# Eight-core GRU: past input cast to f16 on its way in, f16 past chain, contiguous pieces, another order of input sums, and an end without GpSimd reductions

## The chip, the cores and the metric

One Trainium2 chip, 8 cores on two dies (cores 0 to 3 and 4 to 7). All cores run the same program on different data and don't talk to each other. The metric is the device time of the slowest core in microseconds (us).

## The reference

A GRU over 2048 time steps, batch 2, width 512, residual to its input. Every fourth state passes through one more tanh layer before it goes on:

```
z = sigmoid([x_t, h] @ Wz + bz);  r = sigmoid([x_t, h] @ Wr + br)
h_cand = tanh([x_t, r * h] @ Wh + bh)
h_new  = (1 - z) * h + z * h_cand
h_next = where(prop, tanh(h_new @ Wp + bp), h_new)    # prop: every 4th step but the last
out = x + h_new                                       # for every t
```

## The kernel before

Four cores share one batch row; each owns 512 time steps. The recurrence is cut into short runs that start from a guess some steps early and forget it on the way, so that many runs go side by side as columns of one matmul. A core has 65 **own** columns (runs whose outputs it writes) and 64 **past** columns (coarser runs over what came before its share, which only check that the guesses were forgotten). Both are advanced through the same 32 steps `n`, of which 4 to 31 run as the loop; `n % 4 == 0` begins with the extra tanh layer (`own_pass`, `past_pass`).

Numbers are kept as scaled f16 pairs: a high half and a low half (`w_hi`, `w_lo`, `x_hi`, `x_lo`, `h_hi`, `h_lo`, `rh_hi`, `rh_lo`). Own sums use the high halves alone up to step 14 and from step `FULL_FROM = 15` the products hi*hi, lo*hi and hi*lo. Past sums use high halves throughout.

The program of a core has these parts:

- **Input sums.** 24 units (gate R, Z or C; first or second half of the time phases; output block m of 4). A unit is 12 matmuls of 272 columns (`x_unit`: four hi*hi at L958, four hi*lo at L961, four lo*hi at L964) into one of three PSUM banks in turn; ScalarE (even units, L406) and VectorE (odd units, L573) add the bias and move the bank to `x_sums` (`keep`). Meanwhile weights arrive in a ring of five slots, ScalarE rounds a block to its high half (L400), and VectorE makes the low half of it in two operations (`split_w`, L562). For the first block and the own input this is done in pieces (L464, L568, L468, L603).
- **Past input.** Four pieces land in the same ring as f32; GpSimd multiplies each by 512 and rounds it to f16 (L361, `past_hi`). `fill(n, g)` adds a step's past input into the past bank (16 matmuls).
- **Steps.** TensorE runs, for each step, `own_gate` R and Z, `own_candidate`, `past_gate` R and Z, `past_candidate` and three fills, in an order written by hand that lets the one chain cover the other's wait. ScalarE takes the gates and writes the next step's seeds into PSUM; VectorE makes r*h, the new state and its halves; the past state's kept part is GpSimd's (`past_keep`) up to step 14.
- **Range checks.** Twenty reductions (`peak`, L617) find the largest magnitude of each f16 piece: 5 of them among the input sums, 15 one to a step from step 15.
- **End.** GpSimd adds x to the last states (L390, L392), reduces the peaks over all partitions (L386) ahead of the last two outputs, and sums the count of passed checks over all partitions (L394). VectorE compares it (L808); every engine then loads the verdict and branches: a slow serial loop would run if a check had failed.

Order is set by each engine's own instruction list and by semaphores. In PSUM names below, `own_bank` and `past_bank` hold gate sums and `spare` the sums of the extra layer. Matmuls of the steps all stand under L851, so that they are told apart by their operands.

Of the kernel before, what the change touches and what calls it, by code (L numbers as in the profile page):

```python
# [22 lines left out]
ReduceOp = bass.bass_isa.ReduceOp  # L23
# [30 lines left out]
WIDE = PASTS + 1  # L54
assert START < PAST_WARM and FULL_FROM > START
# [16 lines left out]
for place in range(SHARERS):  # L72
# [5 lines left out]
    else:  # L78
        for column in range(PASTS):
# [5 lines left out]
PAST_BEGINS = {n: [(c - OWN, place) for c, place in all_ if c >= OWN] for n, all_ in BEGINS.items()}  # L85

# [20 lines left out]
PEAK_STEPS = list(range(FULL_FROM, LAST - 1))  # L107
PAST_PEAKS = [n for n in PEAK_STEPS if n % PROP != PROP - 1][:PAST_PIECES]
assert len(PEAK_STEPS) == PEAKS - 1 - EARLY_PEAKS

SEAMS = COLS
CHECKS = KT * SEAMS + PEAKS + W_PIECES + OWN_PIECES


def gru_kernel(nc, x_own_in, x_past_in, x_seq_in, w_in, vecs_in, marks_in, out):
    ctx = ExitStack()
    with ctx:  # L117
# [6 lines left out]
        def sem(name):  # L124
# [11 lines left out]
        x_own = sb("x_own", [P, OWN_LEN, KT, OWN_BLOCKS])  # L136
        x_parts = sb("x_parts", [P, 2, OWN_LEN, KT, OWN_BLOCKS], F16)
# [3 lines left out]
        past_sums = (x_parts[:].rearrange("p h t k c -> p (h t k c)").bitcast(F32)[:, 0:2 * kept_steps * KT * PASTS]  # L141
                     .rearrange("p (g n m c) -> p g n m c", g=2, n=kept_steps, m=KT))
        past_hi = sb("past_hi", [P, PAST_LEN, KT, PAST_BLOCKS], F16)
# [5 lines left out]
        bias_seed = sb("bias_seed", [P, len(GATES) + 1, KT])  # L149
# [6 lines left out]
        h_hi, h_lo, rh_hi, rh_lo = [sb(n, [P, KT, OWN], F16) for n in ("h_hi", "h_lo", "rh_hi", "rh_lo")]  # L156
# [5 lines left out]
        past_r, past_z, past_cand, past_prop, past_kept, past_taken = [  # L162
            sb(n, [P, KT, PASTS]) for n in ("past_r", "past_z", "past_cand", "past_prop", "past_kept", "past_taken")]

        past_zh = sb("past_zh", [P, KT, PASTS])
        next_own, next_past = sb("next_own", [P, KT, OWN]), sb("next_past", [P, KT, PASTS])
# [931 lines left out]
```

## Time and profile before

| | |
|---|---|
| median of three runs | 265.03 us (263.78 to 266.54) |
| the profiled execution | 263.07 us |
| its span on the slowest core (core 6) | 261.3 us |
| TensorE matmul busy | 229.3 us (88%), 6277 matmuls |
| VectorE, ScalarE, GpSimd busy | 197.0, 152.1, 49.5 us |
| moved by DMA | 13.71 MB |

The time around the span is 1.8 us. Spans of the cores lie between 259.3 and 261.3 us, so that any core can stand for the others. A busy share is an average over stages with different limits; the rows below are cut by stage.

### The profile page before, as it was taken

To read this page: it belongs to the slowest core of one execution; us is meant where nothing else is said; L and a number is where in the kernel's file an instruction comes from. 1 tells how busy PE (TensorE), PEld (TensorE's weight loads), DVE (VectorE), ACT (ScalarE), POOL (GpSimd) and SP (SyncE) were. 2 spreads that over 40 slices of the span, in tenths; PEclk is the share of its full clock that TensorE was granted. 3 is DMA by queue.
4 is the path that set the end of the run, shared out by engine and by line. 5 is a ranking of instruction groups with operands and counts; after the bars stand their busy time and mean duration, and the time that the engine had idled before them with its cause. 6 is when DMAs were issued, how large, how long until landed. Compare 5 with 4: busy or idle time off the path is not lost.

```text
span 261.3 us, 13962 instructions; the slowest of 8 cores (259.3 to 261.3 us)
## 1 busy us (share of the span) xinstructions
PE 229.3 (88%) x6277; PEld 218.4 (84%) x6277; DVE 197.0 (75%) x424; ACT 152.1 (58%) x384; POOL 49.5 (19%) x52
## 2 busy tenths in 40 slices
PE   1489999499999999999999999999999998999700
PEld 0268788399999999999999999999999998999700
DVE  2448999958888888877788878877777777887720
ACT  3455762149879768854756547656476554865300
POOL 0002309902422332220000000000122220220320
PEclk9999999959999999999999999999999999999955
DMA  5999895000000000000000000000000002000010
GB/s 99 236 298 343 309 339 179 0 3 6 3 5 3 5 4 5 6 3 5 5 3 6 5 3 5 5 3 5 8 3 5 5 3 88 3 5 6 3 82 3
DMA packets 5388, 13.71 MB, mean 52 GB/s; under 512 B 464, under 2 KB 3664, under 8 KB 4560
## 3 DMA queue, kind: packets, MB, share of 16 engines
q1 hardware_dynamic: 5040, 12.72, 15.3%
q8 instruction: 51, 0.84, 1.2%
q10 hardware_dynamic: 288, 0.08, 0.2%
q14 instruction: 9, 0.07, 0.1%
HBM read 11.73 MB, written 1.06 MB: 49 GB/s over the span
## 4 chain that ended last, share of the span: by engine, by line
PE 71%; DVE 11%; issue 5%; DMA 3%; POOLq 2%; SPq 2%; ACT 2%; POOL 1%; DVEq 0%; ACTq 0%
PE own_bank L851 37%; PE past_bank L851 29%; DVE w_store L562 5%; PE spare L851 4%; DMA x_own<-x_own_in 3%; DVE peaks L617 3%; POOLq L117 2%; SPq L327 2%; DVE x_sums L573 1%; POOL y_part L390 1%; POOL y L392 1%; PE own_bank L958 1%; PE own_bank L964 1%; PE own_bank L961 1%; ACT spare L430 0%
## 5 line engine op out<-in xcount | busy, mean ns | idle before, releaser
L851 PE MATMUL own_bank<-h_hi,w_store 128*128 128x65 f16 x1440 | 54.5, 195 | 1.8 <-DVE h_hi L678 0.9
L851 PE MATMUL past_bank<-past_hi,w_store 128*128 128x64 f16 (+1 forms) x1248 | 51.9, 195 | 0.7 <-issue 0.7
L851 PEld LDWEIGHTS own_bank<-h_hi,w_store 128*128 128x128 f16 x1440 | 49.4, 98 | 2.8 <-issue 2.5
L851 PEld LDWEIGHTS past_bank<-past_hi,w_store 128*128 128x128 f16 x1248 | 44.8, 99 | 1.0 <-issue 0.9
L455 ACT ACTIVATE own_bank<-x_sums 128x260 f32<-128x260 f32 x84 | 32.2, 391 | 7.5 <-DVE x_sums L573 5.6
L851 PE MATMUL past_bank<-past_h,w_store 128*128 128x64 f16 x896 | 34.4, 194 | 0.0
L851 PEld LDWEIGHTS past_bank<-past_h,w_store 128*128 128x128 f16 x896 | 29.8, 98 | 0.3
L851 PE MATMUL own_bank<-rh_hi,w_store 128*128 128x65 f16 x720 | 27.3, 194 | 0.4 <-DVE rh_hi L627 0.2
L851 PEld LDWEIGHTS own_bank<-rh_hi,w_store 128*128 128x128 f16 x720 | 24.6, 98 | 0.9 <-issue 0.7
L643 DVE SCALAR_TENSOR_TENSOR taken<-cand,z_gate 128x260 f32<-128x260 f32 x28 | 12.0, 430 | 17.6 <-ACT cand L411 17.1
L361 POOL TENSOR_SCALAR past_hi<-ring 128x1560 f16<-128x1560 f32 x4 | 17.2, 4317 | 34.4 <-DMA ring<-x_past_in 34.4
L958 PE MATMUL own_bank<-x_parts,w_store 128*128 128x272 f16 x96 | 16.2, 291 | 8.5 <-ACT x_parts L468 7.1
L851 PE MATMUL own_bank<-h_lo,w_store 128*128 128x65 f16 x544 | 22.8, 193 | 0.0
L562 DVE SCALAR_TENSOR_TENSOR w_store<-ring,w_store 128x1024 f16<-128x1024 f32 x12 | 22.2, 1865 | 0.0
L411 ACT ACTIVATE cand<-own_bank 128x260 f32<-128x260 f32 x28 | 10.7, 384 | 19.6 <-PE own_bank L851 19.6
L411 ACT ACTIVATE r_gate<-own_bank 128x260 f32<-128x260 f32 x28 | 10.8, 386 | 18.6 <-PE own_bank L851 17.5
L425 ACT ACTIVATE past_bank<-bias_seed 128x256 f32<-128x256 f32 x53 | 20.5, 387 | 1.7
L851 PEld LDWEIGHTS own_bank<-h_lo,w_store 128*128 128x128 f16 x544 | 19.5, 97 | 0.0
L958 PEld LDWEIGHTS own_bank<-x_parts,w_store 128*128 128x128 f16 x96 | 9.0, 100 | 12.0 <-issue 6.3
L851 PE MATMUL past_bank<-past_rh,w_store 128*128 128x64 f16 x448 | 17.8, 194 | 0.0
L617 DVE TENSOR_REDUCE peaks<-w_store 128x1 f32<-128x1024 f16 x14 | 16.9, 1208 | 0.0
L390 POOL TENSOR_SCALAR y_part<-hist 128x260 f32<-128x260 f32 x8 | 8.5, 1064 | 42.6 <-DVE hist L653 35.4
(95 smaller groups left out, 393.7 us busy)
## 6 DMA issues: line engine op xcount, KB each, us to landing
ring<-w_in SPq DMA_DIRECT2D x6, 1024.0 KB, 11.0
ring<-x_past_in SPq DMA_DIRECT2D x4, 780.0 KB, 7.6
out<-y SPq DMA_DIRECT2D x2, 520.0 KB, 3.1
ring<-w_in SPq DMA_DIRECT2D x4, 256.0 KB, 8.1
x_own<-x_own_in SPq DMA_DIRECT2D x2, 272.0 KB, 7.4
x_own<-x_own_in SPq DMA_DIRECT2D x1, 544.0 KB, 8.8
marks<-marks_in ACTq DMA_DIRECT2D x1, 69.5 KB, 6.4
vecs<-vecs_in ACTq DMA_DIRECT2D x1, 10.0 KB, 3.3
```

The lines of the kernel that those rows point to most:

```text
L117: with ctx:
L327: sp.dma_start(staged(0)[:, :, m * P:(m + 1) * P], w_in[:, 0, :, m * P:(m + 1) * P]).then_inc(w_first_loaded[m], 16)
L361: nc.gpsimd.tensor_scalar(past_hi[:, n * PAST_FOLD:(n + 1) * PAST_FOLD], staged(i), X_SCALE, None, ALU.mult).then_inc(past_hi_ready, 1)
L390: nc.gpsimd.tensor_scalar(y_part[:], hist[n % 2][:], 1.0 / X_SCALE, None, ALU.mult).then_inc(y_part_ready, 1)
L411: nc.scalar.activation(dst[:], own_sums[g], func, scale=1.0 / SUM_SCALE).then_inc(own_done[g], 1)
L425: nc.scalar.activation(*past_seed(n + 1, g), ACT.Copy).then_inc(past_seeded[g], 1)
L455: nc.scalar.activation(own_sums[g], x_sums[:, g, phase, :, first:first + OWN], ACT.Copy).then_inc(seeded[g], 1)
L562: nc.vector.scalar_tensor_tensor(w_lo[:, b, some], staged(arrival("w", b))[:, some], W_SCALE, w_hi[:, b, some], ALU.mult, ALU.subtract).th ...
L617: nc.vector.tensor_reduce(peaks[:, i:i + 1], src, axes, ALU.max, apply_absolute_value=True).then_inc(peak_ready, 1)
L643: nc.vector.scalar_tensor_tensor(taken[:], cand[:], X_SCALE, z_gate[:], ALU.mult, ALU.mult).then_inc(taken_ready, 1)
L851: return nc.tensor.matmul(dst, weights, v, start=False, stop=True, skip_group_check=True)
L958: nc.tensor.matmul(x_banks[u % 3], w_hi[:, g, k, outs], x_hi[:, phases, k, :], start=k == 0, stop=False, skip_group_check=True)
```

## The change

- **Layouts.** Weight blocks lie as (output block m, input block k), so that a part of the first block and a piece of the own input are one contiguous run per partition (2048 and 2176 bytes) where they were four runs of 512 and 544. The f16 states `h_hi`, `h_lo`, `rh_hi`, `rh_lo` get rows of 96 elements (192 bytes) for their 65 columns where rows stood 65 elements (130 bytes) apart; the past input gets rows of 72 (144 bytes) where it had 65.
- **Past input.** GpSimd issues four DMAs that write f16 straight into `past_x`, after weight blocks 1, 5, 6 and 6 have landed. The ring and SP's queue hold weights alone; the checks' table `marks` moves from ScalarE's queue to SP's, behind block 1.
- **Past chain.** Gates, state and its intermediate tiles are f16 and the state is unscaled; ScalarE's tanh writes the passed past state itself, without VectorE's multiplication.
- **Order.** Units go R, R, Z, C (first halves), the fills of step 3, then second halves of Z and C; the extra layer ahead of step 4 stands before the last two units. In a unit the lo*hi products come before the hi*lo ones. VectorE rounds the first x piece, ScalarE the others. The five early peaks go to steps from 15 on, two to a step at steps 17, 18, 21, 22 and 25.
- **End.** VectorE writes the last output in one operation, GpSimd reduces nothing: matmuls with a tile of ones sum the checks over the partitions, and VectorE's comparisons count as they go.

The core of the diff:

```diff
+ROW, PAST_ROW = 96, 72
+PAST_AFTER = [1, 5, 6, 6]
+PEAK_STEPS = sorted([*range(FULL_FROM, LAST - 1), *(n for n in range(FULL_FROM, LAST - 5) if n % PROP in (1, 2))])
...
-        past_hi = sb("past_hi", [P, PAST_LEN, KT, PAST_BLOCKS], F16)
+        past_x = sb("past_x", [P, PAST_LEN, KT, PAST_ROW], F16)
-        h_hi, h_lo, rh_hi, rh_lo = [sb(n, [P, KT, OWN], F16) for n in ("h_hi", "h_lo", "rh_hi", "rh_lo")]
+        h_hi, h_lo, rh_hi, rh_lo = [sb(n, [P, KT, ROW], F16)[:, :, 0:OWN] for n in ("h_hi", "h_lo", "rh_hi", "rh_lo")]
...
-        UNITS = [(g, part, m) for g in GATES for part in range(OWN_PARTS) for m in range(KT)]
+        UNITS = [(g, part, m) for g, part in ((R, EARLY), (R, LATE), (Z, EARLY), (C, EARLY), (Z, LATE), (C, LATE)) for m in range(KT)]
+        FIRST_GATE_UNITS = UNITS.index((Z, LATE, 0))
+        FIRST_PASS_UNITS = len(UNITS) - 2
...
             for n in range(PAST_PARTS):
-                i = arrival("past", n)
-                pool.wait_ge(loaded[i], 16)
-                nc.gpsimd.tensor_scalar(past_hi[:, n * PAST_FOLD:(n + 1) * PAST_FOLD], staged(i), X_SCALE, None, ALU.mult).then_inc(past_hi_ready, 1)
+                pool.wait_ge(w_loaded[PAST_AFTER[n] - 1], 16)
+                some = slice(n * PAST_FOLD, (n + 1) * PAST_FOLD)
+                pool.dma_start(past_x[:, some], x_past_in[:, some]).then_inc(past_loaded[n], 16)
...
-                if n == LAST - 1:
-                    pool.wait_ge(peak_ready, PEAKS)
-                    nc.gpsimd.partition_all_reduce(peaks_all[:], peaks[:], P, ReduceOp.max).then_inc(peaks_all_ready, 1)
...
-            pool.wait_ge(passed_ready, 1)
-            nc.gpsimd.partition_all_reduce(n_passed_all[:], n_passed[:], P, ReduceOp.add).then_inc(passed_all_ready, 1)
...
-            def past_passed(q):
-                passed(1, past_prop, past_all_summed, past_done, q)
+            def past_passed(q):
+                n = (q + 1) * PROP
+                ready = past_done[PR] if n in PAST_BEGINS or n == STEPS else past_h_ready
+                act.wait_ge(past_all_summed[PR], q + 1)
+                nc.scalar.activation(past_h[:], p_sums[1], ACT.Tanh, scale=1.0 / W_SCALE).then_inc(ready, 1)
...
-                nc.vector.scalar_tensor_tensor(past_taken[:], past_cand[:], X_SCALE, past_z[:], ALU.mult, ALU.mult).then_inc(past_taken_ready, 1)
+                nc.vector.tensor_tensor(past_taken[:], past_cand[:], past_z[:], ALU.mult).then_inc(past_taken_ready, 1)
...
             past_new_state(LAST)
+            nc.vector.scalar_tensor_tensor(y[:, OWN_LEN - 1], hist[LAST % 2][:], 1.0 / X_SCALE, x_at(LAST),
+                                           ALU.mult, ALU.add).then_inc(last_y_ready, 1)
...
+            for i in range(3):
+                last = nc.tensor.matmul(n_all, ones[:], n_passed[:, i:i + 1], start=i == 0, stop=i == 2, skip_group_check=True)
+            last.then_inc(passed_all_ready, 1)
```

Where it moves instructions, the engines' lists show. On **TensorE**, the passage from the input sums to step 4: each row of 272 columns is four matmuls of a unit, `spare` rows are the extra layer ahead of step 4, `past_hi` rows are fills. Before:

```order
L958 MATMUL own_bank<-x_parts,w_store 128x272 x4
L961 MATMUL own_bank<-x_parts,w_store 128x272 x4
L964 MATMUL own_bank<-x_parts,w_store 128x272 x4
L851 MATMUL spare<-h_hi,w_store 128x65 x16
L851 MATMUL past_bank<-past_hi,w_store 128x65 x32
L851 MATMUL own_bank<-h_hi,w_store 128x65 x32
L851 MATMUL spare<-past_h,w_store 128x64 x16
L851 MATMUL own_bank<-rh_hi,w_store 128x65 x16
L851 MATMUL past_bank<-past_hi,w_store 128x64 x16
```

and now:

```order
L878 MATMUL spare<-h_hi,w_store 128x65 x16
L878 MATMUL spare<-past_h,w_store 128x64 x16
L983 MATMUL own_bank<-x_parts,w_store 128x272 x4
L986 MATMUL own_bank<-x_parts,w_store 128x272 x4
L989 MATMUL own_bank<-x_parts,w_store 128x272 x4
L983 MATMUL own_bank<-x_parts,w_store 128x272 x4
L986 MATMUL own_bank<-x_parts,w_store 128x272 x4
L989 MATMUL own_bank<-x_parts,w_store 128x272 x4
L878 MATMUL past_bank<-past_x,w_store 128x65 x32
L878 MATMUL own_bank<-h_hi,w_store 128x65 x32
L878 MATMUL own_bank<-rh_hi,w_store 128x65 x16
L878 MATMUL past_bank<-past_x,w_store 128x64 x16
```

Both parts of the extra layer moved ahead of the last two units, so that two units stand between them and the gates that need their result.

On **VectorE**, the stretch up to the first state (`h_hi<-cand,z_gate`); `w_store<-ring` rows are halves of a weight split, `x_sums` rows are `keep`, `peaks` rows are range checks. Before:

```order
L562 SCALAR_TENSOR_TENSOR w_store<-ring,w_store 128x1024
L617 TENSOR_REDUCE peaks<-w_store 128x1
L573 TENSOR_SCALAR x_sums<-own_bank,bias_seed 128x4x68
L562 SCALAR_TENSOR_TENSOR w_store<-ring,w_store 128x1024
L705 COPY past_bank<-bias_seed 128x260
L573 TENSOR_SCALAR x_sums<-own_bank,bias_seed 128x4x68
L562 SCALAR_TENSOR_TENSOR w_store<-ring,w_store 128x1024
L663 SCALAR_TENSOR_TENSOR h_hi<-cand,z_gate 128x260
L664 SCALAR_TENSOR_TENSOR hist<-cand,z_gate 128x260
```

and now:

```order
L587 TENSOR_SCALAR x_sums<-own_bank,bias_seed 128x4x68
L681 SCALAR_TENSOR_TENSOR h_hi<-cand,z_gate 128x4x65
L682 SCALAR_TENSOR_TENSOR hist<-cand,z_gate 128x260
L687 TENSOR_TENSOR past_h<-past_cand,past_z 128x256
L723 COPY past_bank<-past_bias_seed 128x260
L723 COPY past_bank<-past_bias_seed 128x4x64
L587 TENSOR_SCALAR x_sums<-own_bank,bias_seed 128x4x68
L577 SCALAR_TENSOR_TENSOR w_store<-ring,w_store 128x1024 x2
```

The first state moved ahead of the last weight split, and the peaks left this stretch.

On **VectorE** at the end, from the last own state on (`r_gate` to `checks` rows compare the ends of runs). Before:

```order
L715 TENSOR_TENSOR past_h<-past_taken,past_kept 128x256
L797 SCALAR_TENSOR_TENSOR r_gate<-prop,next_own 128x260
L799 TENSOR_TENSOR z_gate<-r_gate 128x260
L797 SCALAR_TENSOR_TENSOR past_r<-past_prop,next_past 128x256
L799 TENSOR_TENSOR past_z<-past_r 128x256
L802 TENSOR_TENSOR checks<-z_gate,most_sq 128x260
L802 TENSOR_TENSOR checks<-past_z,most_sq 128x256
L806 TENSOR_REDUCE n_passed<-checks 128x1
L808 TENSOR_SCALAR again<-n_passed_all 128x1
```

and now:

```order
L733 TENSOR_TENSOR past_h<-past_taken,past_kept 128x256
L805 SCALAR_TENSOR_TENSOR y<-hist,x_own 128x260
L810 TENSOR_SCALAR checks<-peaks 128x21
L812 TENSOR_SCALAR checks<-own_bank 128x16
L815 TENSOR_REDUCE n_passed<-checks 128x1
L827 SCALAR_TENSOR_TENSOR r_gate<-prop,next_own 128x260
L829 TENSOR_TENSOR z_gate<-r_gate 128x260
L831 SCALAR_TENSOR_TENSOR checks,n_passed<-z_gate,most_sq 128x260
L825 TENSOR_TENSOR past_r<-past_h,next_past 128x256
L829 TENSOR_TENSOR past_z<-past_r 128x256
L831 SCALAR_TENSOR_TENSOR checks,n_passed<-past_z,most_sq 128x256
L835 TENSOR_SCALAR again<-own_bank 128x1
```

The last output came in ahead of the comparisons, and the count over 553 checks and GpSimd's sum between it and `again` are gone from the tail.

## Rows read from the trace of the kernel before

**Rows 1.** The page's part 2: clock and bytes in 40 equal slices.

```profile
PEclk9999999959999999999999999999999999999955
GB/s 99 236 298 343 309 339 179 0 3 6 3 5 3 5 4 5 6 3 5 5 3 6 5 3 5 5 3 5 8 3 5 5 3 88 3 5 6 3 82 3
```

**Rows 2.** Core 6 by stage: stretch, its us, each engine's busy time, PEclk, DMA.

```profile
8.70:48.40 39.70, 36.98 (x320) 29.23 (x320) 33.82 (x42) 22.02 (x29) 13.61 (x4) 1.00 0.82 267
...
58.60:110.50 51.90, 50.67 (x1556) 49.23 (x1553) 44.48 (x113) 42.08 (x123) 14.56 (x22) 1.00 0.02 4
110.50:244.30 133.80, 132.17 (x4234) 131.42 (x4231) 104.69 (x241) 81.14 (x218) 13.43 (x17) 1.00 0.03 8
```

**Rows 3.** Timeline of the start: first roundings and the first input matmuls.

```profile
4.74 0.63 ACT L464 ACTIVATE w_store<-ring 128x512 f16<-128x512 f32 x1 [1.48 <-DMA ring<-w_in]
...
7.92 0.66 ACT L468 ACTIVATE x_parts<-x_own 128x544 f16<-128x544 f32 x1 [2.55 <-DMA x_own<-x_own_in]
...
8.72 0.61 PE L958 MATMUL own_bank<-x_parts,w_store 128*128 128x272 f16 x2 [5.83 <-ACT x_parts L468]
```

**Rows 4.** The page's part 6: DMA issues, KB each, us to landing.

```profile
ring<-x_past_in SPq DMA_DIRECT2D x4, 780.0 KB, 7.6
out<-y SPq DMA_DIRECT2D x2, 520.0 KB, 3.1
```

**Rows 5.** Timeline: the first matmuls of two successive input units.

```profile
20.29 0.62 PE L958 MATMUL own_bank<-x_parts,w_store 128*128 128x272 f16 x4
...
21.68 0.62 PE L958 MATMUL own_bank<-x_parts,w_store 128*128 128x272 f16 x4
```

**Rows 6.** Timeline, 38 to 59 us: casts, weight splits, first step.

```profile
38.45 1.21 DVE L562 SCALAR_TENSOR_TENSOR w_store<-ring,w_store 128x1024 f16<-128x1024 f32 x1
...
39.17 12.83 POOL L361 TENSOR_SCALAR past_hi<-ring 128x1560 f16<-128x1560 f32 x3 [10.49 <-DMA ring<-x_past_in]
...
48.66 3.50 DVE L562 SCALAR_TENSOR_TENSOR w_store<-ring,w_store 128x1024 f16<-128x1024 f32 x1
...
52.64 1.04 PE L851 MATMUL spare<-h_hi,w_store 128*128 128x65 f16 x16 [4.27 <-DVE h_hi L663]
...
58.66 0.65 PE L851 MATMUL past_bank<-past_hi,w_store 128*128 128x64 f16 x16
```

**Rows 7.** Timeline of TensorE's weight loads, one per matmul, in a step past 15.

```profile
129.21 0.54 PEld L851 LDWEIGHTS past_bank<-past_rh,w_store 128*128 128x128 f16 x16
129.68 1.07 PEld L851 LDWEIGHTS own_bank<-h_hi,w_store 128*128 128x128 f16 x32
130.68 0.57 PEld L851 LDWEIGHTS own_bank<-h_lo,w_store 128*128 128x128 f16 x16
131.19 0.57 PEld L851 LDWEIGHTS past_bank<-past_hi,w_store 128*128 128x128 f16 x16
131.69 1.07 PEld L851 LDWEIGHTS own_bank<-rh_hi,w_store 128*128 128x128 f16 x32
```

**Rows 8.** Groups of instructions: count, busy us, mean ns, idle before.

```profile
L851 PEld LDWEIGHTS own_bank<-h_hi,w_store 128*128 128x128 f16 x1440 | 49.4, 98 | 2.8 <-issue 2.5
L851 PEld LDWEIGHTS past_bank<-past_hi,w_store 128*128 128x128 f16 x1248 | 44.8, 99 | 1.0 <-issue 0.9
...
L690 DVE TENSOR_TENSOR past_rh<-past_r,past_h 128x256 f16<-128x256 f32 x28 | 12.9, 462 | 0.0
...
L617 DVE TENSOR_REDUCE peaks<-w_store 128x1 f32<-128x1024 f16 x14 | 16.9, 1208 | 0.0
```

**Rows 9.** Timeline of the end.

```profile
246.47 0.63 PE L851 MATMUL spare<-past_h,w_store 128*128 128x64 f16 x16 [0.50 <-DVE past_h L715]
...
250.05 0.34 SPq L344 DMA_DIRECT2D out<-y  x1
255.95 0.40 POOL L394 PARTITION_ALL_REDUCE n_passed_all<-n_passed  x1 [5.93 <-issue]
256.39 0.15 DVE L808 TENSOR_SCALAR again<-n_passed_all 128x1 int32<-128x1 f32 x1 [6.15 <-POOL n_passed_all L394]
```

More of the change, by code:

```diff
@@ L483, in seed_first @@
             def seed_first(g):
+                units_of_gate = [u for u, (gate_of, _, _) in enumerate(UNITS) if gate_of == g]
                 for j in range(len(x_banks)):
-                    act.wait_ge(x_kept[j], kept_to(len(UNITS) - 1, j))
+                    act.wait_ge(x_kept[j], kept_to(len(UNITS) - 1 if j == g else units_of_gate[-1], j))
                 seed(START + 1, g)
+            split_first(0)
+            split_x(1)
+            for m in range(1, KT):
+                split_first(m)
+            act.wait_ge(bias_ready, 2)
+            keep(0)
+            split_x(2)
             act.wait_ge(banks_opened, 1)
@@ L491, in _ @@
                 seed_pass(j)
-            after = {2: 1, 4: 2, 8: 3, 10: 4, 12: 5, 14: 6}
-            for u in range(0, len(UNITS), 2):
+            after = {2: 1, 4: 2, 10: 3, 12: 4, 14: 5, 18: 6}
+            for u in range(2, len(UNITS), 2):
+                if u == FIRST_PASS_UNITS:
+                    own_passed(0)
+                    past_passed(0)
                 keep(u)
@@ L573, in keep, with begin @@
                 nc.vector.tensor_scalar(kept_sums(u), x_banks[u % 3], bias_seed[:, g, m:m + 1], None, ALU.add).then_inc(x_kept[u % 3], 1)
-            begins_done = [0]
-            def begin(state, column, place):
+            def begin(state, column, place, ready):
                 one = state[:, :, column:column + 1]
@@ L775, in _ @@
                     past_keep(n)
-                if n in PAST_PEAKS:
-                    dve.wait_ge(past_hi_ready, PAST_PARTS)
-                    peak(OWN_PIECES + W_PIECES + PAST_PEAKS.index(n))
-                elif n in PEAK_STEPS:
+                for _ in range(PEAK_STEPS.count(n)):
+                    if peaks_sought >= PEAKS - 1 - PAST_PIECES:
+                        dve.wait_ge(past_loaded[peaks_sought - (PEAKS - 1 - PAST_PIECES)], 16)
                     peak(peaks_sought)
                     peaks_sought += 1
-            dve.wait_ge(peaks_all_ready, 1)
@@ L798, in _ @@
+            for i, (done, passes, state, scale, following, gap, gap_sq, s0, s1) in enumerate(ends):
+                dve.wait_ge(done[PR], passes)
+                if scale == 1.0:
+                    nc.vector.tensor_tensor(gap[:], state[:], following[:], ALU.subtract).then_inc(check_step, 1)
+                else:
+                    nc.vector.scalar_tensor_tensor(gap[:], state[:], scale, following[:], ALU.mult, ALU.subtract).then_inc(check_step, 1)
                 dve.wait_ge(check_step, 2 * i + 1)
@@ L907, in fill @@
                     for k in range(KT):
-                        last = product(wide_sums[g][:, m, 0:columns], w_hi[:, g, k, m * P:(m + 1) * P],
-                                       past_hi[:, phase, k, first:first + columns])
+                        last = product(wide_sums[g][:, m, 0:columns], w_hi[:, g, m, k],
+                                       past_x[:, phase, k, first:first + columns])
                 if n == START:
```

371 lines of the change are left out of this document (192 added, 179 removed).

## The prediction, made before the changed kernel ran

> **What bounds the kernel now.** I read the page's slices first, then a table of stages, then the timelines of the stages' seams. The slices [rows 1] show the TensorE clock at the full level everywhere but in slice 9 (about 52 to 58 us) and at the end, and input traffic over the first seven. The stages [rows 2] show TensorE busy 36.98 of 39.70 us in the input sums, 50.67 of 51.90 us in the steps to 14 and 132.17 of 133.80 us in the steps from 15; VectorE is busy 104.69 us (78%) of that last stage. So inside the stages only fewer or shorter matmuls help, and beside them three seams are left: the start (first input matmul at 8.72 us [rows 3]), the passage between input sums and step 4 (48.4 to 58.6 us), and the end after 246.5 us [rows 9].
>
> In the passage [rows 6] one sees why TensorE stood: the first matmul after the sums waited 4.27 us for `h_hi`, which VectorE wrote only after a weight split of 3.50 us. The same split took 1.21 us at 38.45 us. What differed is GpSimd, whose three casts run from 39.17 to 52.0 us. After the wait the granted clock is the lower of its two levels, 1.2 GHz for 2.4: 16 matmuls took 1.04 us at 52.64 us, and half as long later.
>
> **The change part by part.**
>
> *Start and passage, one term, up to the fill for step 4's candidate (58.66 us now [rows 6]).* The first weight piece is used at 4.74 us, the first x piece only at 7.92 us [rows 3], though asked for directly behind it; it arrives in 544-byte runs beside pieces asked for later. Now it is one run per partition. At the best slice's 343 GB/s [rows 1] its 278 KB (2176 bytes by 128) take 0.8 us. I take it to be there with the weight piece, and the first matmul one rounding (0.66 us [rows 3]) later: 4.74 + 0.66 = 5.4 us. If half of today's lag between the two stays, it is 7.0 us; if the weight piece gains too, 4.9 us.
>
> A unit takes 1.39 us (21.68 - 20.29 [rows 5]); 20.29 us is the start of the seventh, so that the first six took 11.57 us, 3.2 more than 6 x 1.39. I keep 2.4 of that excess (bounds 1.5 and 3.2), as weights now come sooner. All 24 units: 33.4 + 2.4, end at 41.2 us if nothing else interrupts. Between them stand 32 fills and the 32 matmuls of the extra layer, 2.0 us at the full clock (0.50 per 16 [rows 7]): 43.2 us. Then 32 fills, 32 gate matmuls, r_gate to `rh_hi` and 16 candidate matmuls: 1.0 + 1.0 + 0.5 us, with a wait of about 0.5 that today's half clock hides in part: 46.2 us. Against 58.66 this is **-12.5 us**.
>
> What this costs at nothing and why: the four DMAs that GpSimd issues are waits and issues on an engine with nothing else to do until the first `past_keep`; SP's queue loses four transfers and gains `marks`, so weight blocks don't stand behind the past. The casts are gone, so VectorE's splits should stay near 1.21 us [rows 6]; five peaks leave this stretch. The first state now comes before the last split in VectorE's list, and two units (2.8 us) cover extra layer to gates. If that cover is too short, the wait would be about one chain of tanh, mark and rounding, about 1 us. VectorE was busy 33.82 us in 39.70 [rows 2]; five peaks of 1.21 us [rows 8] go, and with them what the casts stretched, which leaves at most 27.8 us for a stretch of 36. Bounds of the term: -9.5 (x at 7.0, the whole excess, 0.6 of waits) and -14.
>
> *Matmuls of the steps.* Timelines of the weight loads [rows 7] give the pitch from one group's start to the next: 16 on `past_rh` 0.47 us, 32 on `h_hi` 1.00, 16 on `h_lo` 0.51, 16 fills 0.50. That is 29.4, 31.25, 31.9 and 31.25 ns each. The fill and the `past_rh` matmul both have 64 columns in these steps; what differs is the row they read, 130 bytes apart against 128. My reading is that a row which begins in the middle of a 16- or 32-byte piece that the row before ended in costs something. With rows of 192 and 144 bytes none does. If all fall to 29.4: hi (1440 on `h_hi` [rows 8] and 928 on `rh_hi`, 2368 in all) x 1.85 = 4.4; lo (896) x 2.5 = 2.2; fills (1248 [rows 8]) x 1.85 = 2.3; together 8.9 us. The own sums have 65 columns to 64, which row and pitch together hide; 29.4 is the favourable end. Of 8.9 about 0.25 lies before 46.2 us and is in the term above, and about 0.5 I give back for a peak that now stands ahead of a step's bare extra layer. **-8.2 us**; if only fills gain, -2.3 + 0.5; if nothing, +0.5.
>
> That shorter matmuls shorten the time needs TensorE to stay the bound: steps 5 to 14 had 1.23 us without a matmul in 51.90 [rows 2], steps from 15 on 1.63 in 133.80. VectorE's 78% there become 104.69 + 5 x 1.21 in about 127 us, 87%, less what f16 tiles save. In a step with two peaks VectorE has about 104.69/17 = 6.2 us + 1.2 = 7.4 against a step of TensorE of 127/17 = 7.5 us. Even, then; I count 0 (to +1.5).
>
> *f16 in the past chain.* The `past_rh` product took 462 ns with an f32 operand, 28 times [rows 8]. No row has the f16 form; it and its like could cost what they do or a good part less. They lie beside TensorE's work: nothing in the sum, to -1.2 if all waits of steps 5 to 14 (1.23 us) go with them.
>
> *GpSimd's `past_keep`* works on f16 now; it lies beside other work before and after: 0.
>
> *End.* Today `again` stands at 256.39 us behind GpSimd's sum, which started at 255.95 with nothing but GpSimd's own work in the 5.93 us before it [rows 9]. Without it: the last past matmuls end at about 247.1 (246.47 + 0.63 [rows 9]), tanh 0.4, three passes of VectorE at 0.46 [rows 8], a handful of short matmuls and the comparison 0.15, with semaphores between: 249.7 us against 256.54, **-6.9 us**. The last output, which VectorE writes at about 247 us and SP issues then rather than at 250.05, lands 3.1 us after its issue [rows 4], at about 250, level with the verdict. Bounds: -5.5 if that landing comes a us later, -7.2. The 4.8 us from the verdict to the span's end stay.
>
> **Sum.** 263.07 - 12.5 - 8.2 - 6.9 = 235.5 us for an execution like the profiled one. The median of the runs lies 2.0 us above that: 237.4, rounded to **237 us**.
>
> **The rivals.**
>
> *R1, pitch unchanged.* If the 2 ns are not the row's distance but the 65th column or the weights' place, the second term is about +0.5. For it: own matmuls do have a column more. Against it: fills have 64 and still take 31.25 ns. Time: 237 + 8 = 245 us.
>
> *R2, the past input comes too late for its first fills.* Its DMA now is GpSimd's. [Rows 6] show a VectorE operation tripled beside GpSimd's work, so the two do hinder each other, and VectorE was busy 85% of the input sums [rows 2]. The first fills stand behind 16 units: at 5.4 + 2.4 + 16 x 1.39 = 30 us. If the first piece, or a later one at its step, is late enough that TensorE stands for 6 us and the clock falls as now, 9 us go: 246 us. Against it: the first piece is asked for when block 1 has landed, behind 3.2 MB in all, 9.3 us at 343 GB/s [rows 1] and some 3 to begin; it then has 17 us, and 780 KB took 7.6 us to land [rows 4].
>
> The Trainium skill ("SBUF — State Buffer", section "SBUF: two separate sides") speaks for this rival: a DMA from GpSimd's queue has its descriptors written by GpSimd, which a VectorE operation can lock out of a shared port. It says this blocks until the operation ends, not for good; by that rule the loss would be a few operations of 1.21 us, which the 17 us absorb. No row of before has a DMA of this kind.
>
> *R3, VectorE becomes the bound in the steps with two peaks.* At 7.4 us to 7.5 a fifth more work in the list would do: 5 steps x 0.6 us = 3 us, 240 us. For it: 87% on average and hard dependencies in each step. Against it: the f16 operations.
>
> *R4, slower than before.* A DMA that changes type may move in small pieces. The first fills stand between the units in TensorE's list, so that everything behind them waits: each us that piece 0 lands after 30 us costs one. It decides when the piece lands after about 58 us (30 + 28), some 45 us after it was asked for; that is 17 GB/s read for 780 KB where 343 were reached [rows 1]. With three more pieces behind it the time would then be 270 us or more. Nothing in the trace speaks for so slow a transfer, but no row excludes it.
>
> **How the numbers follow.** Forecast (all three terms within their bounds, 233 to 241): 0.62. R1: 0.13, 245. R2: 0.12, 246. R3: 0.10, 240. R4: 0.03. The forecast is the likeliest. The range takes in R1 to R3, up to 247 us, and down to 232, where the first term reaches -14 and the f16 operations and the pitch give all they can. One per cent (2.7 us) is about what a measurement tells from no change; only R4 ends above 262.4, with hardly room between: faster 0.96, same 0.01, slower 0.03.
>
> **What the profile after would show.** First input matmul at about 5.4 us; no lower clock level in the slices around 40 to 50; fill of step 4's candidate at about 46; no wait of several us ahead of the extra layer. Groups of 16 fills, `h_lo` and `rh_hi` 0.47 us apart in the weight loads, 32 on `h_hi` 0.94. The steps from 15 on in about 127 us, with no wait for VectorE above 0.5 us in steps 17, 18, 21, 22, 25. The verdict within 3 us of the last past matmul, and the landing of the last output with it. I would be wrong if TensorE waits for `past_x`, if pitches stand at 31 ns, or if VectorE's peaks show as what released the matmuls.

## The result, and the profile after

The changed kernel takes 245.39 us (244.56 to 245.85, 4 runs) against 264.88 us for the kernel before in the same set; ratio 0.9256 (95% interval 0.9199 to 0.9312). A second set gave 0.9288 (0.9261 to 0.9315). It is 19 us faster; the forecast was 237 us, so that some 8 us of the expected 28 didn't come.

The profiled execution has a span of 243.9 us on its slowest core, core 1 (before: core 6; spans now 239.8 to 243.9). The slices, to be laid beside [rows 1]:

```profile
PEclk9999999999999999999999999999999999999996
...
GB/s 158 276 330 291 316 179 123 26 4 5 3 5 3 7 3 5 4 5 3 5 3 7 3 5 3 5 5 3 7 7 3 5 3 65 31 3 5 4 75 20
```

The lower clock level around 55 us is gone. The stages of core 1, beside [rows 2] (stretch, its length, busy time of TensorE, weight load, VectorE, ScalarE, GpSimd, clock, DMA share, GB/s): input sums, passage, steps to 14, steps from 15.

```profile
5.38:46.40 41.02, 38.25 (x352) 31.01 (x353) 28.27 (x49) 23.33 (x33) 2.35 (x4) 1.00 0.89 231
46.40:49.60 3.20, 2.58 (x82) 2.48 (x80) 1.19 (x3) 1.91 (x6) 0.00 (x0) 1.00 0.00 0
49.60:100.05 50.45, 48.79 (x1558) 47.55 (x1555) 39.95 (x110) 41.25 (x121) 14.39 (x22) 1.00 0.02 4
100.05:233.90 133.85, 130.18 (x4228) 128.59 (x4225) 101.81 (x243) 80.77 (x218) 14.59 (x18) 1.00 0.03 8
```

The last stage lasts as long on this core as on core 6 before (133.85 us to 133.80), with TensorE busy 2 us less: the time saved on matmuls stands there as waits. Since cores differ by up to 4 us, the account below takes the median of the eight cores of each profiled execution. Its marks are starts read from the timelines: of the candidates of steps 4, 15 and 31, of the last matmul of the last past pass, and of `again`; the last column is from `again` to the end.

| us, medians of 8 cores | to step 4 | 4 to 15 | 15 to 31 | 31 to last pass | to `again` | to the end |
|---|---|---|---|---|---|---|
| before | 57.0 | 56.6 | 126.2 | 6.3 | 9.2 | 4.6 |
| changed | 48.2 | 55.5 | 125.4 | 5.5 | 2.8 | 4.8 |
| changed, second set | 48.3 | 55.6 | 124.7 | 5.5 | 2.8 | 4.7 |

So -8.9 us to step 4, -2.7 in the steps, -6.3 at the end (differences taken before rounding). Together they are 17.8 us, where the medians of the runs differ by 19.5: the profiled execution before (263.07 us) was a short one, the one now (245.77 us) a long one.

*Start.* The timeline of core 1, beside [rows 3]:

```profile
5.38 0.61 PE L983 MATMUL own_bank<-x_parts,w_store 128*128 128x272 f16 x2 [2.90 <-DVE x_parts L615]
...
8.05 0.66 ACT L479 ACTIVATE x_parts<-x_own 128x544 f16<-128x544 f32 x1 [3.45 <-DMA x_own<-x_own_in]
...
8.77 0.63 PE L983 MATMUL own_bank<-x_parts,w_store 128*128 128x272 f16 x2 [2.77 <-ACT x_parts L479]
```

The first matmul stands where it was forecast, 5.38 us. But after two matmuls TensorE waits 2.77 us for the second x piece, which landed at 8.0 us. Core 1 is the extreme; the median wait of the eight cores is 1.85 us. Two stretches of the DMA of that core, at 4 to 9 us and at 12 to 17 us, show how much slower data came at first:

```profile
DMA packets 530, 1.05 MB, mean 211 GB/s; under 512 B 54, under 2 KB 54, under 8 KB 530
...
DMA packets 369, 1.70 MB, mean 341 GB/s; under 512 B 40, under 2 KB 168, under 8 KB 172
```

The other cores have 183 to 220 GB/s in the first stretch and 321 to 342 in the second. The rate is not the whole reason: at 211 GB/s the piece's 278 KB take 1.3 us, and on the eight cores it landed 1.8 to 3.3 us after the first.

*Passage.* TensorE's timeline on core 1, beside [rows 6]: the first fills, the extra layer, step 4.

```profile
33.39 1.11 PE L878 MATMUL past_bank<-past_x,w_store 128*128 128x64 f16 x32
34.33 0.63 PE L983 MATMUL own_bank<-x_parts,w_store 128*128 128x272 f16 x4
...
42.67 0.65 PE L878 MATMUL spare<-h_hi,w_store 128*128 128x65 f16 x16
...
46.41 1.14 PE L878 MATMUL past_bank<-past_x,w_store 128*128 128x65 f16 x32
47.38 1.13 PE L878 MATMUL own_bank<-h_hi,w_store 128*128 128x65 f16 x32
49.13 0.65 PE L878 MATMUL own_bank<-rh_hi,w_store 128*128 128x65 f16 x16 [0.62 <-DVE rh_hi L645]
49.62 0.64 PE L878 MATMUL past_bank<-past_x,w_store 128*128 128x64 f16 x16
```

No bracket names `past_x` or the extra layer: nothing waits for the past input, and TensorE has enough other work while the extra layer's result is made. Only `rh_hi` is waited for, 0.62 us.

*Steps.* Weight loads of one step, beside [rows 7]:

```profile
128.83 0.54 PEld L878 LDWEIGHTS past_bank<-past_x,w_store 128*128 128x128 f16 x16
129.30 1.04 PEld L878 LDWEIGHTS own_bank<-rh_hi,w_store 128*128 128x128 f16 x32
130.28 0.55 PEld L878 LDWEIGHTS own_bank<-rh_lo,w_store 128*128 128x128 f16 x16
130.76 0.54 PEld L878 LDWEIGHTS past_bank<-past_x,w_store 128*128 128x128 f16 x16
```

Fills went from 0.50 to 0.47 us a group, own matmuls from 1.00 to 0.98 (or 0.97) for 32 and from 0.51 to 0.48: 30.4 ns each, not 29.4. And two waits on TensorE that are longer than before or new:

```profile
103.73 0.37 PE L878 MATMUL own_bank<-h_hi,w_store 128*128 128x65 f16 x7 [0.81 <-issue]
...
207.05 1.13 PE L878 MATMUL own_bank<-h_hi,w_store 128*128 128x65 f16 x32 [1.42 <-DVE h_hi L696]
```

The second is the wait ahead of step 28's gates behind a range check. Before it was this, on core 6:

```profile
217.11 1.16 PE L851 MATMUL own_bank<-h_hi,w_store 128*128 128x65 f16 x32 [0.92 <-DVE h_hi L678]
```

The first stops TensorE in the middle of a group, with nothing that releases it. Such stops stand at a few places of the program that are the same on all cores, multiples of some 125 matmuls apart, and end 1.2 to 1.6 us after a packet of this row of the page's part 3 has landed (51 packets for 6281 matmuls: one in 123):

```profile
q8 instruction: 51, 0.84, 1.4%
```

Added up over those places (gaps over 70 ns) they are 1.3 us a core before (median; 0.5 to 2.1) and 3.0 us now (1.0 to 4.3), most of it between steps 7 and 17.

*End,* beside [rows 9]:

```profile
235.90 0.34 SPq L362 DMA_DIRECT2D out<-y  x1
...
236.29 0.38 ACT L453 ACTIVATE past_h<-spare 128x256 f16<-128x256 f32 x1 [0.28 <-PE spare L878]
...
238.62 0.23 PE L1037 MATMUL own_bank<-n_passed,ones 128*128 128x1 f16 x3 [2.37 <-DVE checks L831]
238.89 0.16 DVE L835 TENSOR_SCALAR again<-own_bank 128x1 int32<-128x1 f32 x1 [0.32 <-PE own_bank L1037]
```

### The profile page after: what moved, and what is told of

Read it like the earlier page. It is cut to its first block, busy times and chain, and to the rows that moved or that the text cites. A ratio compares the mean times of both kernels' runs of the same rounds, so it can differ in the third digit from the quotient of the medians.

```text
span 243.9 us, 13950 instructions; the slowest of 8 cores (239.8 to 243.9 us)
## 1 busy us (share of the span) xinstructions
PE 223.6 (92%) x6281; PEld 212.5 (87%) x6281; DVE 176.7 (72%) x424; ACT 150.7 (62%) x383; POOL 31.5 (13%) x48
## 4 chain that ended last, share of the span: by engine, by line
PE 83%; DVE 7%; issue 3%; DMA 3%; ACT 2%; SPq 0%; DVEq 0%
PE own_bank L878 38%; PE past_bank L878 26%; PE own_bank L989 5%; PE own_bank L986 5%; PE own_bank L983 5%; PE spare L878 4%; DMA x_own<-x_own_in 3%; DVE h_hi L667 2%; DVE taken L661 1%; ACT cand L422 1%; DVE peaks L635 1%; DVE rh_hi L645 1%; ACT r_gate L422 0%; DVE checks L831 0%; DVE past_kept L716 0%
## 5 line engine op out<-in xcount | busy, mean ns | idle before, releaser
L878 PE MATMUL own_bank<-h_hi,w_store 128*128 128x65 f16 x1440 | 53.1, 193 | 3.7 <-DVE h_hi L696 1.4
L878 PEld LDWEIGHTS own_bank<-h_hi,w_store 128*128 128x128 f16 x1440 | 47.6, 97 | 5.2 <-issue 5.0
L878 PE MATMUL past_bank<-past_x,w_store 128*128 128x64 f16 (+1 forms) x1248 | 49.6, 194 | 0.6 <-issue 0.6
L878 PEld LDWEIGHTS past_bank<-past_x,w_store 128*128 128x128 f16 x1248 | 42.4, 98 | 1.1 <-issue 0.9
L878 PE MATMUL own_bank<-rh_hi,w_store 128*128 128x65 f16 x720 | 26.6, 193 | 1.2 <-DVE rh_hi L645 0.9
L878 PEld LDWEIGHTS own_bank<-rh_hi,w_store 128*128 128x128 f16 x720 | 23.9, 97 | 1.8 <-issue 1.6
L422 ACT ACTIVATE cand<-own_bank 128x260 f32<-128x260 f32 x28 | 10.8, 384 | 19.5 <-PE own_bank L878 19.5
L878 PE MATMUL own_bank<-h_lo,w_store 128*128 128x65 f16 x544 | 22.0, 193 | 0.0
L436 ACT ACTIVATE past_bank<-past_bias_seed 128x256 f32<-128x256 f32 x53 | 20.5, 387 | 1.7
L983 PE MATMUL own_bank<-x_parts,w_store 128*128 128x272 f16 x96 | 16.3, 293 | 5.7 <-DVE x_parts L615 2.9
L422 ACT ACTIVATE z_gate<-own_bank 128x260 f32<-128x260 f32 x28 | 10.7, 381 | 9.3 <-PE own_bank L878 9.3
L989 PE MATMUL own_bank<-x_parts,w_store 128*128 128x272 f16 x96 | 16.0, 292 | 0.0
L986 PE MATMUL own_bank<-x_parts,w_store 128*128 128x272 f16 x96 | 16.0, 292 | 0.0
```

Source lines behind the costliest of these rows:

```text
L422: nc.scalar.activation(dst[:], own_sums[g], func, scale=1.0 / SUM_SCALE).then_inc(own_done[g], 1)
L436: nc.scalar.activation(*past_seed(n + 1, g), ACT.Copy).then_inc(past_seeded[g], 1)
L878: return nc.tensor.matmul(dst, weights, v, start=False, stop=True, skip_group_check=True)
L983: nc.tensor.matmul(x_banks[u % 3], w_hi[:, g, m, k], x_hi[:, part, k], start=k == 0, stop=False, skip_group_check=True)
L986: nc.tensor.matmul(x_banks[u % 3], w_lo[:, g, m, k], x_hi[:, part, k], start=False, stop=False, skip_group_check=True)
L989: last = nc.tensor.matmul(x_banks[u % 3], w_hi[:, g, m, k], x_lo[:, part, k], start=False, stop=k == KT - 1, skip_group_check=True)
```

## The experiments

Each kernel is the changed one with one edit. Ratios are to the kernel before, run beside it; stage times are medians of the eight cores, as in the table.

**What rows the matmuls read.** Two kernels:

```diff
-ROW, PAST_ROW = 96, 72
+ROW, PAST_ROW = 65, 65      # and 65, 72 in the second
```

> The changed kernel with rows of 130 bytes again for the own f16 states and the past input. It tells what the wider rows are worth. In the changed kernel a group of 32 own matmuls stands 0.97 us from the next and 16 fills 0.47; before it was 1.00 and 0.50. Theory A (the rows set the pitch, and part of the gain was lost again to waits that appear when TensorE is faster, among them stops at fixed places of its program some 125 matmuls apart): 1.00 and 0.50 come back, raw 5.8 us, but the stops shrink again, so the time is only 2 to 4 us longer, 247.5 to 249.5. Theory B (the added waits come from the rest of the change, not from the pace): the pitch comes back and the waits stay, 5 to 6 us longer, 250.5 to 251.5. Theory C (the pitch has another cause): no change, 245.4.

> The changed kernel with rows of 130 bytes for the four own f16 states alone; the past input keeps its 144. It splits the run with both: theory A (each tensor's own row sets its own matmuls' pitch) expects 32 own matmuls 1.00 us apart, fills still 0.47, raw 3.5 us, in time 1 to 2.5 us longer (246.4 to 248); if the fills' pitch depended on the matmuls around them, fills would be at 0.50 too.

Weight loads of the second, `own65`:

```profile
127.11 1.06 PEld L878 LDWEIGHTS own_bank<-h_hi,w_store 128*128 128x128 f16 x32
128.10 0.57 PEld L878 LDWEIGHTS own_bank<-h_lo,w_store 128*128 128x128 f16 x16
128.61 0.54 PEld L878 LDWEIGHTS past_bank<-past_x,w_store 128*128 128x128 f16 x16
129.08 1.07 PEld L878 LDWEIGHTS own_bank<-rh_hi,w_store 128*128 128x128 f16 x32
```

and of the first, `rows65`:

```profile
128.91 1.06 PEld L878 LDWEIGHTS own_bank<-rh_hi,w_store 128*128 128x128 f16 x32
129.90 0.57 PEld L878 LDWEIGHTS own_bank<-rh_lo,w_store 128*128 128x128 f16 x16
130.41 0.56 PEld L878 LDWEIGHTS past_bank<-past_x,w_store 128*128 128x128 f16 x16
130.90 0.54 PEld L878 LDWEIGHTS past_bank<-past_h,w_store 128*128 128x128 f16 x16
```

Each tensor's own row sets the pitch of its own matmuls: own groups of 32 are back at 0.99 to 1.00 us in both, fills at 0.49 to 0.50 only where their rows are 130 bytes. In time: `rows65` 248.48 us, 0.9367 (0.9343 to 0.9392); `own65` 247.38 us, 0.9347 (0.9326 to 0.9369), so that the wide rows are worth 2 to 3 us of raw 5.8 (2368 x 0.9 + 896 x 1.5 + 1248 x 1.85 ns). That is theory A's size. The stops fell to 1.3 us in `rows65`, the size of before, but stayed at 2.8 us in `own65`, so a slower pace lessens them, and not in proportion (one profiled execution each). The waits of TensorE for other engines between step 4 and the last pass (distances of over 70 ns to a matmul that waits for a semaphore, less 30 ns, medians) are 5.7 us in `rows65` for 7.4 in the changed kernel and 7.3 in its second set. So of the raw 5.8 us some 1.7 go into longer stops and 1.7 into longer waits, and 2.4 are left, which is what the times show.

**The past chain in f16.** The six past tiles in f32:

```diff
-            sb(n, [P, KT, PASTS], F16) for n in ("past_r", "past_z", ...)]
+            sb(n, [P, KT, PASTS]) for n in ("past_r", "past_z", ...)]
```

> The changed kernel with the past chain's gates, candidate, taken, kept and product tiles in f32 (the state and the reset state stay f16). VectorE's past operations go from about 0.29 to 0.43 us each. The prediction counted f16 there at nothing (0 to -1.2 us). Theory A (they lie beside TensorE's work): within 0.5 us of the changed kernel. Theory B (at the new pace VectorE's list is tight in each step): 1 us or more longer, as waits ahead of candidates and of the past's gates.

247.93 us, 0.9349 (0.9319 to 0.9378): about 2 us longer. Steps 4 to 15 took 56.5 us for 55.5, 15 to 31 125.9 for 124.7 and 125.4, the last pass 0.4 and the way to `again` 0.3 more. In size that is theory B: what was counted at nothing is worth 2 us. Its reason is borne out only in part: the waits of TensorE for other engines, counted as above, are 8.1 us, 0.7 to 0.8 more. In this one execution the stops grew as well, by 1 to 2 us by the same reckoning of gaps; whether the f32 tiles bring that about stays open.

**Range checks.** Step 27 without one, first with two long ones in step 26 (`no27`), then with the long ones in steps 16, 20, 24, 28 (`peaks_quads`):

```diff
-PEAK_STEPS = sorted([*range(FULL_FROM, LAST - 1), *(n for n in range(FULL_FROM, LAST - 5) if n % PROP in (1, 2))])
+PEAK_STEPS = sorted([*(n for n in range(FULL_FROM, LAST - 1) if n != 27), *(n for n in range(FULL_FROM, LAST - 4) if n % PROP in (1, 2))])
+# peaks_quads also: the four past pieces are taken at steps 16, 20, 24, 28
```

> The changed kernel without a range check in step 27; step 26 has two instead. The wait ahead of the gates of step 28 is 1.58 us in the changed kernel, where VectorE still reduces a past piece (1.76 us) when ScalarE has the extra layer's tanh done. Theory A (the check is what holds the state back): the wait falls to 0.7 to 0.8 us, time 244.3 to 244.8. Theory B (a step with two checks has no room left at this end of the list): the gain comes back as a wait in step 26 or 27, 245.4 or more.

> The changed kernel without a range check in step 27, as in the run without it, but with the four long checks of past pieces (1.76 us) in steps 16, 20, 24 and 28, which are a third longer than the others, and the short ones (1.21 us) doubled in step 26. In the run without a check in 27 the wait ahead of step 28 fell from 1.58 to 0.86 us and came back as 1.19 us ahead of step 27's candidate, behind two long checks. Theory A (room decides: two short checks fit in step 26, a long one in a long step): 0.86 and at most 0.3 us, 0.5 to 0.8 us shorter than the changed kernel. Theory B (any check at the end of the list is on the path): no gain.

TensorE in `no27` (candidate of step 27, gates of step 28):

```profile
198.30 1.13 PE L878 MATMUL own_bank<-rh_hi,w_store 128*128 128x65 f16 x32 [1.02 <-DVE rh_hi L645]
...
204.47 0.70 PE L878 MATMUL own_bank<-h_hi,w_store 128*128 128x65 f16 x18 [0.69 <-DVE h_hi L696]
```

and in `peaks_quads`:

```profile
198.29 1.13 PE L881 MATMUL own_bank<-rh_hi,w_store 128*128 128x65 f16 x32
...
204.45 0.74 PE L881 MATMUL own_bank<-h_hi,w_store 128*128 128x65 f16 x19 [0.69 <-DVE h_hi L699]
```

A bracket counts idle time after the modelled end of the matmul before; the expectations' 1.58, 0.86 and 1.19 us are distances between starts, less 30 ns. `no27` moved the wait (246.10 us, 0.9285, 0.9258 to 0.9312: no gain). In `peaks_quads` the one ahead of step 27's candidate is gone and the shorter one ahead of step 28 stays: steps 15 to 31 in 123.8 us, 245.15 us, 0.9234 (0.9207 to 0.9261). It has the lowest ratio here, by about 1 us, but its interval overlaps the changed kernel's, so that a gain in time is not shown.

**What made the gap in the passage.** The changed kernel alone as control (`after_again`); with three GpSimd casts beside VectorE (`casts`); with the extra layer behind all units (`passlast`); with both.

```diff
+            for n in range(3):
+                nc.gpsimd.tensor_scalar(cast_to[:, n], x_flat[:, 0:1560], X_SCALE, None, ALU.mult)
...  # passlast: ScalarE's and VectorE's part of the extra layer moves behind the units too
-        FIRST_PASS_UNITS = len(UNITS) - 2
+        FIRST_PASS_UNITS = len(UNITS)
```

> The changed kernel itself, unedited, beside the three others of this set, as what they are compared with: 245 to 246.

> The changed kernel with three GpSimd casts of 1560 elements a partition from f32 to f16 put back behind GpSimd's last DMA issue, from the own input into a tile that nobody reads: the load beside VectorE that the kernel before had, in the stretch of the last units, first state and extra layer, with nobody waiting for the casts themselves. Theory A (the casts made VectorE slow and so the gap ahead of the first steps, and the lower clock): VectorE's operations beside them take 2 to 3 times as long, TensorE stands 1 to 4 us in the passage, and the time is 1 to 6 us longer than the changed kernel's. Theory B (the new order, first state ahead of the last split and two units behind the extra layer, covers even that): VectorE's operations are as slow, TensorE doesn't stand, no more than 0.5 us.

> The changed kernel with the extra layer ahead of step 4 behind all 24 units, where two units stood behind it; no casts. Theory A (the two units cover the chain of tanh, mark and rounding): TensorE stands some 1 to 1.5 us less what 32 fills cover (1.0 us), so that 0.3 to 1 us is lost, without a fall of the clock. Theory B (the order was the cause of the long gap before): 3 us or more and the lower clock level.

> Both edits: the extra layer behind all units, and the three GpSimd casts. Theory A (casts and order together made the gap of the kernel before): VectorE's part of the chain from tanh to the rounded state stretches beside the casts, TensorE stands 2 to 5 us ahead of step 4, 2 to 5 us longer than the changed kernel. Theory B (each costs its own): the sum of the two runs alone.

Measured: 245.42, 249.91, 245.18 and 250.33 us, ratios 0.9288, 0.9471, 0.9284 and 0.9472 (each within 0.004). The passage of `casts` on core 6:

```profile
35.37 1.22 DVE L583 SCALAR_TENSOR_TENSOR w_store<-ring,w_store 128x1024 f16<-128x1024 f32 x1
36.36 12.53 POOL L385 TENSOR_SCALAR cast_to<-x_own 128x1560 f16<-128x1560 f32 x3
...
36.91 3.05 DVE L687 SCALAR_TENSOR_TENSOR h_hi<-cand,z_gate 128x260 f16<-128x260 f32 x1
...
41.09 0.48 DVE L593 TENSOR_SCALAR x_sums<-own_bank,bias_seed 128x272 f32<-128x272 f32 x1
41.49 7.55 DVE L583 SCALAR_TENSOR_TENSOR w_store<-ring,w_store 128x1024 f16<-128x1024 f32 x2
...
50.07 1.15 PE L884 MATMUL own_bank<-h_hi,w_store 128*128 128x65 f16 x18 [3.43 <-DVE h_hi L702]
```

The casts alone bring the picture of [rows 6] back: a split takes 3.8 us for 1.2, the rounding of a state 3.05 for 0.42, TensorE waits 3.43 us, and slice 9 of the page shows the lower clock level again. They cost 4.5 us, 3.8 of it before step 4's candidate (52.1 us for 48.3 in the control) and the rest behind it, where the lower clock lasts on: 16 matmuls took 1.04 us at 52.22 us, for 0.65 in the changed kernel. The place of the extra layer costs nothing without them, less than either theory had for it (step 4 at 48.4 us: the 32 fills of step 4 cover the chain by themselves), and nothing measurable beside them, so that the two edits together cost their sum. The place of the first state in VectorE's list was not tried alone, nor were the weights' new layout and the new order of units.

The Trainium skill ("SBUF — State Buffer", section "SBUF: two separate sides") says that a VectorE operation with two SBUF operands and a GpSimd operation that reads SBUF exclude each other for the whole instruction. The trace agrees in the main: the state's rounding and the splits read two SBUF tiles and stretched to 3 us and more, while `keep`, which reads its tile from PSUM, took 0.48 us among them. One row doesn't fit by its times: `hist`, right behind the rounding, reads the same two tiles and took 0.42 us at 39.88 us, while the first cast's record runs to 40.59 us; ends of GpSimd's records are rough.

**The end.** The counts summed by GpSimd again:

```diff
-                last = nc.tensor.matmul(n_all, ones[:], n_passed[:, i:i + 1], start=i == 0, stop=i == 2, skip_group_check=True)
+            nc.gpsimd.partition_all_reduce(n_passed_all[:], n_passed[:], P, ReduceOp.add).then_inc(passed_all_ready, 1)
```

> The changed kernel with one of the two GpSimd reductions back: the three counts are summed over the partitions by GpSimd, where matmuls with a tile of ones do it now, and VectorE adds them. Theory A (GpSimd's sum is slow in itself): the verdict comes some 5 to 6 us later after the counts are ready, as in the kernel before (0.40 us of it shown as its own work), 5 to 6 us longer in all, 250.5 to 251.5. Theory B (what was slow before was GpSimd's queue: y and the other reduction ahead of it): 0.5 to 2 us longer.

```profile
227.28 1.09 POOL L403 TENSOR_SCALAR y_part<-hist 128x260 f32<-128x260 f32 x1 [4.89 <-DVE hist L673]
228.45 0.69 POOL L405 TENSOR_TENSOR y<-y_part,x_own 128x260 f32<-128x260 f32 x1
238.52 0.43 POOL L407 PARTITION_ALL_REDUCE n_passed_all<-n_passed  x1 [9.38 <-DVE checks L833]
```

246.50 us, 0.9290 (0.9260 to 0.9321), not told apart from the changed kernel; from the last pass to `again` 3.3 us for 2.8, 0.2 of it VectorE's added sum. GpSimd's reduction is not slow: it started 0.1 us after its input. What was slow before stands between an ordinary operation of GpSimd and a reduction, in either order. The timeline of GpSimd before shows it each time:

```profile
238.53 0.44 POOL L386 PARTITION_ALL_REDUCE peaks_all<-peaks  x1 [5.84 <-issue]
245.98 1.08 POOL L390 TENSOR_SCALAR y_part<-hist 128x260 f32<-128x260 f32 x1 [7.02 <-issue]
```

and 5.93 us in [rows 9]. In `endgp` GpSimd had ended its last ordinary operation at 229.1 us and had 9.4 us for the same switch. The Trainium skill ("GPSIMD Engine Reference", section "2.1 Instruction dispatch") says that the first call of a freshly loaded GpSimd function waits some 6 us for its code without an instruction in the profile; 5.84 and 5.93 us ahead of the reductions agree; the 7.02 us on the way back from a reduction to an ordinary operation are a us more. That `endgp` hides it in the idle time is read from these rows; a run with GpSimd kept busy up to the end was not made.

**The second x piece.** By another queue (`x1act`), and with the pieces behind it held back (`hold`):

```diff
-            load_x(1)
+            act.dma_start(x_own[:, part, ks], x_own_in[:, part, ks]).then_inc(x_own_loaded[1], 16)   # ahead of vecs
...
+            sp.wait_ge(x_own_loaded[1], 16)                                                           # hold: ahead of load_first(1)
```

> The changed kernel with the second piece of the own input issued from ScalarE's queue, ahead of the bias vectors, where SP issued it third. In the changed kernel it lands at 8.0 us, 3.3 us after the first, and TensorE stands that long inside its first unit. Theory A (it stands in line behind and among SP's other pieces): it lands at about 5.5 us, the first unit goes through, step 4 starts 1.5 to 3 us earlier, time 242.5 to 244. Theory B (the memory side is slow for everything before about 8 us, whatever the queue): it lands at 7 us or later, 245 or above, and the bias or the first weight piece comes later.

> The changed kernel with SP waiting for the second x piece before it issues the other three pieces of the first weight block. In the changed kernel the second x piece lands at 6.7 to 8.0 us, 2 to 3 us after the first, while the pieces behind it already move. Theory A (they take its share): it lands at 5.5 to 6.2 us and TensorE's wait inside the first unit falls from 3 us to about 1, but the second weight piece comes at 8 to 9 us, so step 4 starts between 1 us earlier and 0.5 us later. Theory B (the piece is slow by itself): it lands at 6.7 us or later, and step 4 starts 1 to 2 us later.

`x1act`: the second piece lands at 4.7 to 7.4 us (7.2 us in the median before the edit), but the first x piece now at 6.2 to 9.0 us where it landed at 4.6 to 5.0; step 4 starts at 48.2 us as before; 246.93 us, 0.9320 (0.9282 to 0.9358). `hold`: it lands at 6.2 to 7.1 us with nothing of SP's queue behind it; the third x piece and weight block 1 land some 3 us later, step 4 stands at 51.5 us, 249.41 us, 0.9394 (0.9363 to 0.9424). The times are on theory B's side in both, the landings between the two theories. Another order only moves the wait, and a slow rate for all pieces together doesn't explain it either: in `hold` a core moved only 0.38 to 0.84 MB between 4 and 9 us, for 0.92 to 1.10 in the changed kernel, and the piece came 0.5 us earlier in the median. Why these pieces are slow (the eight cores' common start, or the way they lie in memory) stays open.

## Why the prediction came out as it did, step by step

- **First matmul at 5.4 us:** right (5.38; 5.17 to 5.58 on the cores).
- **The sum up to step 4, -12.5 us; measured -8.9.** The term that was mis-sized is the excess of the first six units over 1.39 us each, kept at 2.4 us: it measured 4.8 us (median of the cores; 3.5 to 5.8, and 4.4 in the second set). Part of that is a wrong count. These are the starts of the second to the fifth unit before, and 20.29 us [rows 5] is that of the sixth, not of the seventh (the first unit's four hi*hi products stand in two pairs, at 8.72 and 10.59 us):

```profile
12.83 1.11 PE L958 MATMUL own_bank<-x_parts,w_store 128*128 128x272 f16 x4
...
14.79 0.62 PE L958 MATMUL own_bank<-x_parts,w_store 128*128 128x272 f16 x4
...
17.50 0.64 PE L958 MATMUL own_bank<-x_parts,w_store 128*128 128x272 f16 x4 [1.16 <-ACT x_sums L406]
...
18.90 0.62 PE L958 MATMUL own_bank<-x_parts,w_store 128*128 128x272 f16 x4
```

  So 11.57 us were five units, and the excess then was 4.6 us, not 3.2; it did not shrink. On core 1 the first three units now took 9.9 us for 4.2: 2.8 us for the second x piece, whose landing the prediction doesn't price, 2.6 us at the slow start (24 matmuls at 227 ns for 116, though the granted clock of that stretch is 1.00), and 0.3 us more. The fill of step 4's candidate stood at 48.65 us (median) for a forecast of 46.2, and these 2.4 us are that excess. The other 1.1 us are the reference: the 12.5 us were counted from core 6, at 58.66 us the latest of its eight cores at that mark (median 57.55). Of what was gained, 3.0 us are the earlier first matmul, and 3.8 us are what the casts cost up to this mark; the rest was not taken apart.
- **Passage without a stop and without the lower clock:** right, and for the reason given: with the casts back, 4.5 us are lost again. The cover that the text counted on, two units behind the extra layer, was not needed.
- **Past input in time (R2 and R4 did not come about):** the first fills at 33.39 us wait for nothing.
- **Pitch, -8.2 us; measured -2.7 in the steps.** Here a size failed and a condition. The size: rows do set the pitch, so R1 is wrong for the fills; but own matmuls stop at 30.4 ns, and for that half of their 2 ns R1's 65th column holds: 32 fills of 65 columns stand 0.97 us from what follows (46.41 to 47.38), 32 of 64 columns 0.94 (33.39 to 34.33), with the same tensor. That is 3.1 us less (3264 x 0.95). (Of the 928 matmuls counted on `rh_hi`, 208 are the extra layer's on `h_hi`; the 2368 are right.) The condition was that TensorE stays the bound: of the 5.8 us left, 2 to 3 reach the time; some 1.7 us went to longer stops in TensorE's program, which the forecast didn't know of, and as much to longer waits for the other engines. And f16 in the past chain, counted at 0, gave 2 us; without it the steps would hardly have become shorter.
- **Two checks in a step (R3):** R3 did not come about. On core 6 it took 7.22 us from one candidate to the next in steps 17, 18, 21 and 22, with two short checks each, for 7.43 to 7.45 before with one; steps 16, 20 and 24, with one check in both, went from 7.21 or 7.22 to 7.05 to 7.07. So a second short check costs nothing there; step 25 gained only 0.1 us. The long check in step 27 makes the wait ahead of step 28's gates 1.42 us for 0.92 before, the 0.5 us that was given back for it.
- **End, -6.9 us; measured -6.3** from last pass to `again`. Right in size, and the way to it too; but what went is, as far as the rows tell, the price of a switch on GpSimd, of which the sum itself is 0.4 us.

By the medians of the cores the forecast's sum was 9.7 us too large: 3.6 at the start, 5.5 in the steps, 0.6 at the end. That R1's number, 245 us, is the measured one is luck: its mechanism accounts for about 3 us of raw matmul time, and the rest came from elsewhere.

## What to carry to other kernels

When an engine at 98% gets faster matmuls, price the gain as a bound: take the raw sum, then ask which wait on another engine is now late, and count only part of it until a run says more (here 2 to 3 of 5.8 us). A start is priced from its own rows, piece by piece and with its units counted one by one, not at the best slice's rate. Keep GpSimd idle beside VectorE operations on two SBUF tiles, and keep ordinary GpSimd work well ahead of its reductions.

## What the runs showed of the hardware

- A row's distance in SBUF sets the pitch of matmuls that read it: 31.25 ns at 130 bytes, 29.4 at 128 and 144 for 64 columns, 30.4 at 192 for 65.
- TensorE stops up to 0.97 us at fixed places of its program, multiples of some 125 matmuls apart, behind 16 KB packets of the instruction queue; the sum differs from core to core (1.0 to 4.3 us in the changed kernel). That it waits for code is read from the trace alone.
- Between 4 and 9 us the input of the eight cores ran at 183 to 220 GB/s a core, between 12 and 17 us at 321 to 342.
